# Splitting a step's messages into three 16-bit parts one step later, on two engines

### What does this kernel compute?

```python
xs, xd = x[src], x[dst]
F_s = householder(relu([xs, xd] @ W1.T + b1) @ W2.T + b2)
F_d = householder(relu([xd, xs] @ W1.T + b1) @ W2.T + b2)
L_sd = -einsum('eki,ekj->eij', F_s, F_d)
msg_s = coef * einsum('eij,ej->ei', L_sd, xd)
msg_d = coef * einsum('eji,ej->ei', L_sd, xs)
out = relu(x - zeros.at[src].add(msg_s) - zeros.at[dst].add(msg_d))
```

### Which lines change?

The five instructions of `split3` leave the end of a step's `diffuse`. Their work is done in the following step: ScalarE casts the first part (`first`) at the top of its step and the second (`second`) after two of its source-row copies; VectorE subtracts (`rest`) after `transposed` and again (`third`) after `places`, and this last subtraction writes bf16 itself, so that its cast is gone. `sums` and the store of the parts wait for `third` as they waited for the split. On SyncE two loads move ahead of the steps.

```diff
 # ScalarE
+                    def first(it, y):
+                        hold(act, f["zz"], it + 2)
+                        nc.scalar.copy(both(wZp[:, y, :, :, 0, :]), both(wzz[:, :, :, :])).then_inc(f["c0"], 1)
+                    def second(it, y):
+                        hold(act, f["r1"], it + 2)
+                        nc.scalar.copy(both(wZp[:, y, :, :, 1, :]), both(wres[:, :, :, :])).then_inc(f["c1"], 1)
                     def step(it, t, q, mixed, expand):
                         y = q % 2
                         hold(act, f["work"], it + 1)
+                        first(it - 1, 1 - y)
                         for h in range(2):
                             act.wait_ge(f["xd_ps"], 2 * it + h + 1)
...
                         if expand:
                             source_rows(it + LEAD, 0)
                             source_rows(it + LEAD, 1)
+                        second(it - 1, 1 - y)
                         act.wait_ge(f[f"tile{y}"], 16 * (2 * t + q // 2 + 1))
...
 # VectorE, end of diffuse
                         dve.drain().then_inc(f["work"], 1)
                         hold(dve, f[f"zst{y}"], 16 * (2 * t + q // 2 + 1))
-                        split3(dve, lambda i: both(wZp[:, y, :, :, i, :]), both(wzz[:, :, :, :]), both(wres[:, :, :, :])).then_inc(f["parts"], 1)
-                    dve.sem_inc(f["parts"], 1)
+                        dve.sem_inc(f["zz"], 1)
+                    def rest(it, y):
+                        hold(dve, f["c0"], it + 2)
+                        nc.vector.tensor_tensor(both(wres[:, :, :, :]), both(wzz[:, :, :, :]), both(wZp[:, y, :, :, 0, :]), ALU.subtract)
+                        dve.drain().then_inc(f["r1"], 1)
+                    def third(it, y):
+                        hold(dve, f["c1"], it + 2)
+                        nc.vector.tensor_tensor(both(wZp[:, y, :, :, 2, :]), both(wres[:, :, :, :]), both(wZp[:, y, :, :, 1, :]), ALU.subtract)
+                        dve.drain().then_inc(f["parts"], 1)
+                    nc.vector.memset(wzz[:, :, :, :], 0.0)
+                    dve.drain().then_inc(f["zz"], 1)
 # VectorE, step
                         if expand:
                             if known(t, q + LEAD + 1):
                                 transposed(it + LEAD + 1)
+                        rest(it - 1, 1 - q % 2)
                         if not isinstance(t, int) or it + 1 < ITERS:
                             turned(it + 1)
...
                         places(it, q % 2)
+                        third(it - 1, 1 - q % 2)
                         diffuse(it, t, q)
```

More of the change, by code:

```diff
@@ L1295, in edge_network @@
             f = {n: sem("B_" + n) for n in (
-                "keyt", "keyf", "w", "wt", "wtc", "xd_ps", "xd", "v_sb", "sq", "zst0", "zst1", "zw", "added", "winb", "wst",
+                "keyt", "keyf", "w", "wt", "wtc", "xd_ps", "xd", "v_sb", "sq", "zst0", "zst1", "zw", "added", "winb", "wst", "zz", "c0", "r1", "c1",
                 "s_red", "run0", "run1", "oh", "ohfree", "s_ps", "s_sb", "src", "srcst",
@@ L1618, in window_sync @@
                     window_places(1)
+                    for b in range(2):
+                        places(b, b, 1)
                     for _ in steps(sp, step):
-                        for b in range(2):
-                            places(b, b, 1)
+                        pass
                     for b in range(MIXED + 2, BUCKETS):
@@ L1645, in source_rows @@
                         nc.scalar.copy(wZS[:, 512 * e:512 * (e + 1)], banks[e % 2][:, :]).then_inc(f["e_sb"], 1)
+                    def first(it, y):
[4 more added lines that the diff above has]
+                        nc.scalar.copy(both(wZp[:, y, :, :, 1, :]), both(wres[:, :, :, :])).then_inc(f["c1"], 1)
+                    both = lambda v: v.rearrange("p k j m -> p (k j) m")
                     def step(it, t, q, mixed, expand):
@@ L1705, in window_act @@
                         pass
+                    first(ITERS - 1, 1)
+                    second(ITERS - 1, 1)
                     for b in range(MIXED, BUCKETS):
@@ L1877, in diffuse @@
                         hold(dve, f[f"zst{y}"], 16 * (2 * t + q // 2 + 1))
-                        both = lambda v: v.rearrange("p k j m -> p (k j) m")
-                        split3(dve, lambda i: both(wZp[:, y, :, :, i, :]), both(wzz[:, :, :, :]), both(wres[:, :, :, :])).then_inc(f["parts"], 1)
-                    dve.sem_inc(f["parts"], 1)
+                        dve.sem_inc(f["zz"], 1)
+                    both = lambda v: v.rearrange("p k j m -> p (k j) m")
+                    def rest(it, y):
[8 more added lines that the diff above has]
+                    dve.drain().then_inc(f["zz"], 1)
                     for y in range(2):
@@ L1939, in window_dve @@
                         onehots(0, 0, 1)
+                    rest(ITERS - 1, 1)
+                    third(ITERS - 1, 1)
                     hold(dve, f["zw"], ITERS + 1)
```

### What does the profiler show before the change?

The page is one execution under the profiler, slowest core; times in us unless marked ns, Lnnn a source line. Parts: engine busy times, 40 slices in busy tenths (PEclk is TensorE's granted clock), DMA queues, the critical chain, the costliest instruction groups (busy, mean ns, idle before and its releaser), DMA issues. The chain is left out here.

```text
span 7128.3 us, 189755 instructions
## 1 busy us (share of the span) xinstructions
PE 4746.0 (67%) x75203; PEld 4068.5 (57%) x75203; DVE 4532.8 (64%) x4592; ACT 3321.5 (47%) x4896; POOL 624.2 (9%) x794
## 2 busy tenths in 40 slices
PE   0002989898898988999435776666666667676630
PEld 0002888888888888899334554555455555454420
DVE  9902444444444444445133888999999999999961
ACT  5986555555555555542012444444444444444400
POOL 0002100000000000000000001111111111110010
PEclk9995666666666666666556777888887887787755
DMA  9305434443443443431127676777776777775422
GB/s 264 122 3 196 132 115 119 121 123 116 120 127 115 128 120 115 120 89 18 22 93 230 179 205 185 195 197 202 196 204 188 204 192 206 193 202 131 102 67 49
DMA packets 1517661, 1016.90 MB, mean 143 GB/s; under 512 B 1408792, under 2 KB 1409018, under 8 KB 1453031
## 3 DMA queue, kind: packets, MB, share of 16 engines
q1 hardware_dynamic: 1435320, 719.18, 39.0%
q0 software_dynamic: 45472, 260.14, 9.9%
q10 hardware_dynamic: 36102, 25.57, 1.4%
HBM read 715.71 MB, written 288.97 MB: 141 GB/s over the span
## 5 line engine op out<-in xcount | busy, mean ns | idle before, releaser
L956 PE MATMUL bank<-embC,A_GS 128*128 128x16 f32 x6464 | 1364.0, 369 | 18.1 <-issue 14.9
L956 PEld LDWEIGHTS bank<-embC,A_GS 128*128 128x128 f32 x6464 | 1356.0, 326 | 31.1 <-issue 30.8
L893 ACT COPY A_GS<-bank 128x512 f32<-128x512 f32 x800 | 468.7, 586 | 1057.3 <-PE bank L940 1035.5
L1025 DVE TENSOR_TENSOR A_win<-bank,A_win 128x32 f32<-128x32 f32 x101 | 21.5, 213 | 1348.9 <-PE bank L956 1348.5
L940 PE MATMUL bank<-A_W,A_XM 128*128 128x128 bf16 x9600 | 790.1, 254 | 13.5 <-DVEq L1018 2.0
L940 PEld LDWEIGHTS bank<-A_W,A_XM 128*128 128x128 bf16 x9600 | 759.3, 117 | 47.5 <-issue 41.1
L879 ACT ACTIVATE A_junk<-A_RB 128x4096 bf16<-128x4096 bf16 x196 | 708.7, 3616 | 13.2
L1017 DVE TENSOR_TENSOR A_XM<-A_X,A_MK 128x4096 bf16<-128x4096 bf16 x300 | 669.6, 2287 | 12.1 <-issue 7.7
L1740 PE MATMUL bank<-B_XB,B_RB 128*128 128x32 bf16 x18816 | 519.9, 179 | 163.0 <-issue 66.9
L1673 ACT ACTIVATE B_H<-bank,b1c 128x512 f32<-128x512 f32 x800 | 484.0, 688 | 267.7 <-PE bank L1770 267.7
L1740 PEld LDWEIGHTS bank<-B_XB,B_RB 128*128 128x128 bf16 x18816 | 500.7, 98 | 182.0 <-issue 177.8
(11 more groups left out here) (241 smaller groups left out, 7117.7 us busy)
## 6 DMA issues: line engine op xcount, KB each, us to landing
A_RB<-relt SPq DMA_DIRECT2D x98, 2048.0 KB, 7.4
B_RB<-relt SPq DMA_DIRECT2D x174, 1024.0 KB
B_WT<-reld SPq DMA_DIRECT2D x100, 1024.0 KB, 10.0
B_GB<-zs SPq DMA_DIRECT2D x100, 512.0 KB, 12.6
zd<-zeros SPq DMA_DIRECT2D x100, 384.0 KB
A_X<-zx SPq DMA_DIRECT2D x100, 384.0 KB, 8.9
zd<-B_Zp SPq DMA_DIRECT2D x100, 384.0 KB, 8.2
B_RB<-relt ACTq DMA_DIRECT2D x22, 1024.0 KB
```

Of the source, the lines that this page charges most:

```text
L893: nc.scalar.copy(aGS[:, y, 512 * c:512 * (c + 1)], banks[2 + c % 2][:, :]).then_inc(f["g_sb"], 1)
L956: last = nc.tensor.matmul(banks[6][:, D * k:D * (k + 1)], aGS[:, y, P * k:P * (k + 1)], embC[:, :], start=True, stop=True)
```

### What were the times without the change?

| | |
|---|---|
| median of three runs (lowest to highest) | 7127.31 us (7125.02 to 7127.68) |
| the profiled execution's own time, its span | 7130.07 us, 7128.3 us |
| mean granted TensorE clock | 0.714 |
| first to last record of the write of `wzz` (L1875) | 3910.7 to 6816.7 us |
| VectorE busy, windows 5000:5100, 5300:5400, 6000:6100 | 92.13, 92.84, 92.87 us of 100 |
| ScalarE busy, the same windows | 44.45, 41.26, 48.28 us of 100 |
| granted clock, the same windows | 0.83, 0.80, 0.83 |
| ScalarE copies: 128x512 f32 from PSUM (L1645), from SBUF (L1660) | 586 ns, 622 ns |
| VectorE: half of `wRB` (L1891), subtraction of the split (L250) | 1279 ns, 1225 ns |
| matmuls of one bucket's source rows, 192 (L1740, at 4382.73 us) | 5.20 us |

### What was expected?

VectorE was taken to bound the second layer before; the change would end the engines' overlap. The 72 mixed expanding, 16 unmixed and last 12 steps lose 1512 + 384 + 90, about 1990 us: 9100 us, between 8760 and 9420.

### Faster or slower?

Slower: a run takes 29.6% more time than it did.

| | before | after |
|---|---|---|
| median of four runs (lowest to highest) | 7126.77 us (7125.02 to 7127.68) | 9233.3 us (9226.85 to 9238.45) |
| the profiled execution's own time, its span | 7130.07 us, 7128.3 us | 9238.45 us, 9236.6 us |
| mean granted TensorE clock | 0.714 | 0.642 |
| in the window 5000:6000, VectorE busy, granted clock | 926.40 us, 0.81 | 498.05 us, 0.63 |
| last record of the write of `wzz` | 6816.7 us | 8922.4 us |

The changed kernel takes 1.2956 times as long (95% interval 1.2933 to 1.2978), 2106 us more. Nearly all of the difference lies in the hundred steps of the second layer: the first write of `wzz` is at 3884.9 us before and 3902.4 us after (the 3910.7 us of the table further up is only the first one behind 3900 us), and from the first to the last one it is 2931.8 us before and 5020.0 us after, 2088 us more.

The account below looks back on a forecast made before the run.

Parts of the forecast that it names:

- VectorE bounds the layer: Second layer before: VectorE over 92% busy in a 30.1 us step; ScalarE and TensorE work ahead, an overlap the change loses.
- a second loop: Through `wRB`: source-row copies follow `first`, then matmuls, reload, `transposed` and `rest`; `second`, with all ScalarE behind it, waits for `rest`.
- The sum for a mixed expanding step: Second layer, from the end of one `diffuse`: terms of 48.5 us, 51 us with a lower clock; 72 steps lose 21 us each.
- Until the half is free: Expanding step, after `diffuse`: cast, copies and matmuls until the second half of `wRB` is free, about 6 us.
- the reload: Load of the second half of `wRB` in expanding steps: some 8 us, estimated below a same-size load's 10.0 us.
- from `transposed` to the transposes: Expanding step, after the reload: `transposed`, `rest`, `second` and four copies, 6.3 us.
- from there to the end of the second relu: Expanding step: from the transposes to the end of the second relu, 11.3 us.
- The term that was left out: Between second relu and layer two: the sum goes from 11.3 us, ending at that relu, straight to 3.4 us from layer two.
- The lower clock: TensorE, idle longer, may run at a lower clock in places: an expanding step of 51 us instead of 48.5 us.
- an unmixed one: Expanding step without mixing, 16 in the second layer: 51 us, 27 us before, a loss of 24 us each.
- one of the last twelve: Step without expansion, so no reload: about 35 us, 27.6 us before, a loss of 7.5 us each.
- The way to the other side: ScalarE's late start absorbed, VectorE stays the bound, a hundred steps lose 2.1 us each: 6920 us; chance of faster 0.02.

### Why was the prediction right?

The main cause is the order of ScalarE's program. The first cast stands at the top of ScalarE's step and needs the messages that VectorE has only just finished; in the steady step read from the trace (6000 to 6054 us) copies whose input had long been there stood 12.2 us behind that cast. So ScalarE's work for the next step, and what TensorE does with its results, starts after the reflections of the step before instead of beside them. With nothing changed but the place of the two casts on ScalarE (behind layer two's first activation and behind the second relu) the kernel took 7836.34 us, 1397 of the 2106 us less; with the last subtraction moved ahead of the bucket one-hots as well it took 7224.54 us, 1.0139 times the kernel before, with the same instructions. The work that was handed over is thus not what costs most of the time: in that order 102 us are left, and their cause stays open. Both casts were moved together. That the first one has the larger part is read from the kernel in which only the first subtraction was moved, ahead of `transposed`: there the second cast hardly ever waits, the 13 us ahead of the first one stay, and it took 8696.46 us.

Point by point:

- That VectorE bounds the layer, that ScalarE and TensorE work ahead, and that the change takes this away: right. VectorE's busy time in the window 5000:6000 fell from 926.40 to 498.05 us. In the steady step ScalarE waits 13.07 us ahead of the cast. The gathered rows that its next copies read were in PSUM at 6002.94, and the copies come behind the cast, at 6015.14. The Trainium skill ("TensorE: Matmul & The Clock Gate", the table under the title) gives ScalarE and VectorE a strict first-in-first-out queue. By that rule a ready copy cannot pass a waiting cast, and the trace agrees: it starts 12.2 us after its input is there.
- That a second loop closes through the single one-hot buffer `wRB`: right. VectorE waits 9.46 us for its second half in the same step. With the first subtraction moved ahead of that wait, alone, the kernel took 8696.46 us, 537 us less, 6 us for each of the 88 expanding steps; the twelve without a reload did not change (40.8 us).
- The sum for a mixed expanding step, from one `diffuse` to the next, 48.5 us at the clock of before and 51 us with a lower one, against 53.27 us in the same step. Until the half is free 6.5 us (6 predicted); the reload 5.35 us (8); from `transposed` to the transposes 5.5 us (6.3); from there to the end of the second relu 13.1 us (11.3); from layer two to the next reflections 3.6 us (3.4); `diffuse` 13.6 us (13.5). Unrounded that is 47.8 us.
- The term that was left out, the step of the forecast that was wrong: from the end of the second relu (6044.37) to layer two's second half (6049.85) TensorE waits and works 5.5 us for `sums`. The bucket one-hots wait 7.90 us for the matmuls that read the previous ones, since these matmuls are late too; the last subtraction stands behind the one-hots on VectorE, and `sums`, which TensorE has ahead of layer two, waits for it. The prediction has nothing between the second relu and layer two. With that subtraction moved ahead of the one-hots, alone, the kernel took 8728.1 us: 505 us less, 6 us for each of the 84 mixed steps; the unmixed ones did not get shorter (49.4 us, 49.1 in the changed kernel).
- The reload was set too long, 8 us from a load of the same size that took 10.0 us to land before. It took 4.7 us in the median, and that other load 7.2 us, in a kernel whose DMA engines are busy 0.39 of the window 5000:6000 instead of 0.74. Too much here makes up for about half of what is missing in the term before. So it is in part luck that the time came out only 133 us above the forecast; the mechanism is no luck, as the three moves show.
- The lower clock was right and was sized as a guess, 2.5 us a step. The granted clock is 0.50, the lower level of 1.2 GHz, in 10 us in which TensorE runs nothing, since ScalarE is held by the reload, and in the 6 us behind them, as the windows of the changed kernel show (us, TensorE, its weight loads, VectorE, ScalarE, GpSimd, clock, DMA share, GB/s):

```profile
6021.00:6031.00 10.00, 0.00 (x0) 0.00 (x0) 3.71 (x3) 2.55 (x4) 0.00 (x0) 0.50 0.96 265
6031.00:6037.00 6.00, 4.73 (x35) 2.88 (x36) 0.00 (x0) 2.30 (x5) 1.18 (x2) 0.50 0.42 175
6037.00:6046.00 9.00, 4.12 (x66) 2.34 (x63) 7.39 (x4) 5.21 (x10) 4.58 (x2) 0.88 0.27 87
```

  The eight transposes there take 1.94 us and the first layer's matmuls 2.09 us, where they took 1.29 and 1.14 us in the kernel before, at a granted clock of 1.00 (5329 to 5337 us). These 1.6 us are most of the 1.8 us by which the term from the transposes to the second relu was short.
- By stages, in the mean: a mixed expanding step 52.7 us (51 predicted), an unmixed one 49.1 us (51), one of the last twelve 40.8 us (35). The last miss is the same left-out wait: those steps are mixed, and with the last subtraction moved ahead of the one-hots, alone, they took 34.8 us.
- The way to the other side, 6920 us if VectorE had stayed the bound: no order tried came to it. In the best of them, both moves together, VectorE is busy 845.43 of the 1000 us of that window, and the kernel took 7224.54 us.

### What carries over to other kernels?

Before work is handed to an idle engine, look at where in that engine's program it lands: an instruction that waits for the bound engine's newest result holds back everything queued behind it, as the first cast did here, and an engine at 44% busy, as ScalarE was before, can be the one that gives the bound engine its next input. Write down what each wait is released by and follow it once around the step; a chain that comes back to its own start is the new step time, and moving the waiting instruction behind work that does not need it can give the time back without taking any work away.

### What did the runs show of the hardware?

A load of 1024 KB has no fixed time to landing: the same issue of `B_WT` took 10.0 us in the median before and 7.2 us after, at a DMA share of 0.74 and 0.39 in the window 5000:6000. The share alone does not set it, for in the kernel with only ScalarE's casts moved it took 10.1 us at a share of 0.55; what does, no run isolates. A cast of 128x1024 f32 to bf16 takes 1045 ns on ScalarE, against 697 ns on VectorE before. The Trainium skill ("VectorE: DVE Perf Modes", the section on the TRN2 errata) puts a ScalarE operation from SBUF at 224 cycles and one for each element; an estimate from it, (224 + 1024) / 1.2 GHz, is 1040 ns, and the trace agrees. The last subtraction takes 1.22 us whether it writes f32 or bf16, so the cast that it replaces is saved in full on VectorE.
